# Feed-forward of a decoder layer: load order, place of h's scale and of the first rounding

## Chip, cores and metric

One core of a Trainium2 chip runs the whole decoder layer as one program. The metric is the device time in microseconds of one execution; the kernel before takes 1389.32 us (median of three runs, 1388.57 to 1391.53).

## What is computed

The layer takes x (16 sequences, 224 rows, 512 columns) and adds three sublayers in turn: self-attention, cross-attention and a feed-forward. The change is in the feed-forward alone, whose weights are ternary and whose activations are rounded to 8 bits with one scale per row:

```python
def _act_quant(x):
    scale = 127.0 / jnp.clip(jnp.max(jnp.abs(x), axis=-1, keepdims=True), 1e-05)
    xq = jnp.clip(jnp.round(x * scale), -128.0, 127.0) / scale
...
gate = jax.nn.silu(_bitlinear(x, w_gate))      # 512 -> 2048
up = _bitlinear(x, w_up)                       # 512 -> 2048
return _bitlinear(gate * up, w_down)           # 2048 -> 512
...
x = x + _L0_ffn_ref(_layernorm(x, axis=-1), L0_ffn_w_gate, L0_ffn_w_up, L0_ffn_w_down)
```

## The kernel before

The 3584 rows are cut into NT = 28 tiles of 128 rows. Each engine runs its own program, a function `body(i)` for i from -1 to 28, and works in it on several tiles at once: on tile i ("here"), on the end of tile i-1 ("before"), on the turned input of tile i+1 ("ahead") and on the norm of tile i+2 ("ahead2"). `whole_run` writes bodies -1, 0 and 1 out, loops over pairs of bodies, and writes the last ones out. Order on an engine is the order of the code; between engines only semaphores count.

The work of a tile: VectorE takes the statistics of its rows (`statistics`, bn_stats, then `aggregate`) from the buffer `tile_x` (`x_in` in the code); GpSimd makes the reciprocal standard deviation out of seven small operations (`reciprocal_std`); VectorE normalises to y (`normalise`), takes its largest value and its scales (`largest_y`, `unit_y`, `scales_y`). ScalarE rounds y (`round_y`), VectorE makes it int8 (`quantise_y`), TensorE turns it (`turn_y`), and ScalarE copies it to `y_t`. TensorE then does four chunks of gate and up (`gate_up`, each 4 + 4 matmuls of 512 columns); ScalarE applies `silu` to each chunk, VectorE multiplies with up (`inner`) and takes the largest value of the chunk (`largest`). From the four maxima VectorE makes h's scale (`largest_h`, `unit_h`, `scales_h`). One body later ScalarE rounds h in two halves (`round_h`), VectorE makes int8 of each (`quantise_h`), TensorE turns each (`turn_h`), ScalarE copies each, TensorE does 16 matmuls (`down`), and VectorE adds the rows read a second time (`residual`, from `x_res`, to `x_out`), which SyncE's DMA queue stores.

TensorE's order in a body is gate and up of chunks 0, 1 and 2, `turn_h` of the first half, `turn_y`, `turn_h` of the second half, gate and up of chunk 3, `down`. Two waits tie its third chunk to the others: `gate_up` of chunk c needs `silu` and `inner` of the chunk two before it, since there are two PSUM buffers each. VectorE's order ends with the scales and then the residual of tile i-1.

Of the kernel before, what the change touches and what calls it, by code (L numbers as in the profile page):

```python
# [1603 lines left out]
NT = B * S // P  # L1604
# [5 lines left out]
def feed_forward(nc, x2, w_ternary, w_mean, tile_norm, first, out):  # L1610
# [7 lines left out]
    with ExitStack() as ctx:  # L1618
# [6 lines left out]
        def sem(name):  # L1625
            return ctx.enter_context(nc.semaphore("ff_" + name))
# [3 lines left out]
        x_in, y, bn, mean_var, rstd, rs_tmp, newton = tile_norm  # L1630
# [27 lines left out]
        x_loaded = [sem(f"x_loaded{n}") for n in range(2)]  # L1658
# [5 lines left out]
        y_ready = sem("y_ready")  # L1664
# [20 lines left out]
        def whole_run(engine, body):  # L1685

            body(-1)
            body(0)
            body(1)
            with engine.Fori(1, NT // 2 - 1) as j:  # L1690
                body(2 * j, parity=0)
                body(2 * j + 1, parity=1)
            body(NT - 2)
            body(NT - 1)
            body(NT)

        def load_count(i, p):
            return 16 * (i // 2 + 1) if isinstance(i, int) else 8 * i + (16 - 8 * p)
# [1 line left out]
        def tile_rows(tensor, i):  # L1700
            return tensor[bass.ds(i * P, P), :]

        def stages(i, parity):

            p = i % 2 if parity is None else parity
            return (p, *(parity is not None or 0 <= i + n < NT for n in (-1, 0, 1, 2)))

        @block.sync
        def _(sp):

            sp.dma_start(x_in[0][:], tile_rows(x2, 2)).then_inc(x_loaded[0], 16)

            for n in range(2):
                sp.wait_ge(first.signs_stored[n], 16 * (B // 2))
                sp.wait_ge(first.x2_stored[n], 16 * (B // 2))

            def body(i, parity=None):
                p, before, here, ahead, ahead2 = stages(i, parity)
                if here:
                    if parity is not None or i >= 2:  # L1720
                        sp.wait_ge(out_ready, i - 1)
                    sp.dma_start(x_res[p][:], tile_rows(x2, i)).then_inc(res_loaded[p], 16)
                if here and ahead2 and not (parity is None and i == 0):
                    sp.wait_ge(y_ready, i)
                    sp.dma_start(x_in[p][:], tile_rows(x2, i + 2)).then_inc(x_loaded[p], 16)
                if parity is None and i == 0:
                    sp.dma_start(down_w[:], w_ternary[:, 2 * D:3 * D].rearrange("(c p) n -> p c n", p=128)
                                 ).then_inc(down_w_loaded, 16)
                if before:
                    sp.wait_ge(out_ready, i)  # L1730
                    sp.dma_start(tile_rows(out, i - 1), x_out[1 - p][:]).then_inc(out_stored[1 - p], 16)

            whole_run(sp, body)
            sp.wait_ge(out_stored[0], 16 * (NT // 2))
            sp.wait_ge(out_stored[1], 16 * (NT // 2))
# [19 lines left out]
        @block.scalar  # L1755
        def _(act):
            nc.scalar.activation(warm[:], round_bias[:], ACT.Silu)

            def unpacked(pairs, chunks):

                return pairs.bitcast(I8).rearrange("p (c n r) -> p c r n", c=chunks, r=2)

            def round_y(i):

                act.wait_ge(scale_y_ready, i + 1)
                nc.scalar.activation(y_round[:], y[:], ACT.Identity, bias=round_bias[:], scale=scale_y[:]
                                     ).then_inc(y_rounded, 1)

            def round_h(i, p, n):

                act.wait_ge(scale_h_ready, i + 1)
                nc.scalar.activation(h_round[:, n * 1024:(n + 1) * 1024], h[p][:, n * 1024:(n + 1) * 1024],
                                     ACT.Identity, bias=round_bias[:], scale=scale_h[:]).then_inc(h_rounded, 1)

            def silu(i, p, c):
                if c == 0:
                    act.wait_ge(scales_y_ready, i + 1)
                act.wait_ge(gate_filled, 4 * i + c + 1)
                if not (isinstance(i, int) and 4 * i + c < 2):
                    act.wait_ge(h_ready, 4 * i + c - 1)  # L1780
                nc.scalar.activation(gate[c % 2][:], gate_psum[c % 2][:], ACT.Silu, scale=scale_gate[p][:]
                                     ).then_inc(gate_ready, 1)

            def turn_y(i, p):
                act.wait_ge(y_turned, i + 1)
                nc.scalar.copy(y_t[p][:].rearrange("p (c r) n -> p c r n", r=2), unpacked(yt_psum[:, 0:D // 2], KC // 2)
                               ).then_inc(y_t_ready, 1)

            def turn_h(i, n):
                act.wait_ge(h_turned, 2 * i + n + 1)  # L1790
                nc.scalar.copy(h_t[:, 8 * n:8 * n + 8, :].rearrange("p (c r) n -> p c r n", r=2),  # L1791
                               unpacked(ht_psum[n][:, 0:512], 4)).then_inc(h_t_ready, 1)

            def body(i, parity=None):
                p, before, here, ahead, ahead2 = stages(i, parity)
                if here:
                    silu(i, p, 0)
                if before:
                    round_h(i - 1, 1 - p, 0)
                if ahead and not (parity is None and i == -1):  # L1800
                    round_y(i + 1)
                if before:
                    round_h(i - 1, 1 - p, 1)
                if here:
                    silu(i, p, 1)
                    silu(i, p, 2)
                if before:
                    turn_h(i - 1, 0)
                    turn_h(i - 1, 1)
                if ahead and not (parity is None and i == -1):  # L1810
                    turn_y(i + 1, 1 - p)
                if here:
                    silu(i, p, 3)

            whole_run(act, body)

        @block.vector
        def _(dve):
# [53 lines left out]
            def largest_h(i):  # L1872
                dve.wait_ge(max_ready, 4 * i + 4)
                nc.vector.tensor_reduce(h_top[:], h_max[:], AX_X, ALU.max).then_inc(h_step, 1)

            def unit_h(i):
                dve.wait_ge(h_step, 2 * i + 1)
                nc.vector.tensor_scalar(h_unit[:], h_top[:], TINY, 1.0 / QMAX, ALU.max, ALU.mult).then_inc(h_step, 1)

            def scales_h(i, p):  # L1880

                dve.wait_ge(h_step, 2 * i + 2)
                nc.vector.reciprocal(scale_h[:], h_unit[:]).then_inc(scale_h_ready, 1)
                nc.vector.tensor_tensor(scale_down[p][:], h_unit[:], w_mean[:, 2:3], ALU.mult)
# [14 lines left out]
            def body(i, parity=None):  # L1899
                p, before, here, ahead, ahead2 = stages(i, parity)  # L1900
                if here:
                    inner(i, p, 0)
                if before:
                    quantise_h(i - 1, 0)
                if here:
                    largest(i, p, 0)
                if ahead and not (parity is None and i == -1):
                    quantise_y(i + 1)
                if before:
                    quantise_h(i - 1, 1)  # L1910
                if here:
                    inner(i, p, 1)
                if ahead2:
                    statistics(i + 2, p)
                if here:
                    largest(i, p, 1)
                if ahead2:
                    dve.wait_ge(bn_step, i + 2)
                if here:
                    inner(i, p, 2)  # L1920
                if ahead2 and here:
                    aggregate(p)
                if here:
                    largest(i, p, 2)
                    inner(i, p, 3)
                if ahead2 and not here:
                    aggregate(p)
                if here:
                    largest(i, p, 3)

                if ahead2:
                    normalise(i + 2, p)
                if here:
                    largest_h(i)
                if ahead2:
                    largest_y(i + 2)
                if here:
                    unit_h(i)
                if ahead2:
                    unit_y(i + 2)  # L1940
                if here:
                    scales_h(i, p)
                if ahead2:
                    scales_y(i + 2, p)
                if before:
                    residual(i - 1, 1 - p)
# [238 lines left out]
```

## Time and profile before

| | us |
|---|---|
| median of three runs | 1389.32 |
| lowest, highest | 1388.57, 1391.53 |
| profiled execution, its own time | 1391.16 |
| its span, first to last instruction | 1389.4 |
| TensorE busy in the span | 1351.6 |
| VectorE busy | 1020.1 |
| ScalarE busy | 787.5 |
| GpSimd busy | 429.5 |

The feed-forward's first matmul is at 1063.64 us of the span and its last instruction of VectorE at 1385.01, so the stage is some 325 us. Busy times are means over three stages with different limits; what the change touches has to be read from the stage itself. A busy TensorE is not one at its peak, since the ends of matmuls are modelled: starts of the same matmul in consecutive tiles measure it better.

### The profile page before, as it was taken

How to read it: one execution, taken by the hardware profiler on the slowest of the kernel's cores; microseconds unless marked ns; L12 is line 12 of the kernel's file. 1: busy time of each engine (PE TensorE's matmuls, PEld its weight loads, DVE VectorE, ACT ScalarE, POOL GpSimd, SP SyncE).
4: the chain of work that ended last, by engine and by line, in shares of the span. 5: the costliest groups of instructions: out<-in, count | busy, mean ns of one | idle time of the engine just before them, and what ended most of it. 6: DMA issues, size and time to landing. Idle time of an engine off the chain costs nothing. (4 is left out here: it accounts for less than half of the span.)

```text
span 1389.4 us, 30471 instructions
## 1 busy us (share of the span) xinstructions
PE 1351.6 (97%) x10298; PEld 1066.2 (77%) x10298; DVE 1020.1 (73%) x2986; ACT 787.5 (57%) x2043; POOL 429.5 (31%) x731
## 2 busy tenths in 40 slices
PE   6999999999999999899999999999998999999998
PEld 5788888888888887699999999999995444444443
DVE  6666666666766666587777676776766889898986
ACT  4566666666666666543443444433442777776665
POOL 4666666666666665210000000010001111111110
PEclk9899999999999999999999999999999999999999
DMA  7222222211122224186566655566546122212121
GB/s 228 73 64 64 63 62 62 62 62 62 62 62 63 64 63 160 58 241 191 187 200 216 197 171 182 191 213 194 175 150 220 46 75 75 76 68 68 68 68 46
DMA packets 73643, 161.71 MB, mean 116 GB/s; under 512 B 4768, under 2 KB 11408, under 8 KB 73584
## 3 DMA queue, kind: packets, MB, share of 16 engines
q1 hardware_dynamic: 73584, 160.94, 36.5%
q8 instruction: 34, 0.56, 0.2%
q14 instruction: 25, 0.20, 0.0%
HBM read 132.61 MB, written 28.31 MB: 116 GB/s over the span
## 5 line engine op out<-in xcount | busy, mean ns | idle before, releaser
L388 ACT ACTIVATE sa_probs<-sa_scores,sa_neg_max 112x224 f32<-112x224 f32 x256 | 116.4, 455 | 62.1 <-DVE sa_neg_max L561 62.1
L561 DVE CUSTOM_DVE_ANT_0 sa_scores<-sa_scores,sa_mask 112x224 f32<-112x224 f32 (+1 forms) x512 | 151.5, 365 | 0.0
L304 POOL TENSOR_TENSOR sa_probs<-sa_probs,sa_rsums 112x896 f32<-112x896 f32 x64 | 107.6, 1682 | 110.8 <-DVE sa_rsums L567 110.8
L571 DVE COPY sa_probs_t<-sa_turned 112x336 f32<-112x336 f32 x128 | 64.2, 501 | 86.5 <-PE sa_turned L774 86.5
L43 POOL TENSOR_TENSOR rs_tmp<-mean_var,newton 112x2 f32<-112x2 f32 x31 | 8.2, 263 | 371.1 <-DVE mean_var L1374 371.1
L1501 PE MATMUL ca_bank<-ca_pt_hi,ca_ctx_hi 125*128 125x224 f32 x384 | 105.2, 274 | 1.5 <-DVE ca_pt_lo L1420 1.5
L1501 PE MATMUL ca_bank<-ca_pt_lo,ca_ctx_hi 125*128 125x224 f32 x384 | 105.2, 274 | 0.0
L1501 PE MATMUL ca_bank<-ca_pt_hi,ca_ctx_lo 125*128 125x224 f32 x384 | 105.2, 274 | 0.0
L294 POOL TENSOR_TENSOR sa_swapped<-sa_swapped,sa_sin 128x448 f32<-128x448 f32 x64 | 74.9, 1170 | 92.3 <-DVE sa_swapped L551 92.3
L2003 PE MATMUL ff_down_psum<-ff_down_w,ff_h_t 128*128 128x512 bf16 x448 | 103.0, 384 | 0.3 <-ACT ff_h_t L1791 0.3
L43 POOL TENSOR_TENSOR tile_tmp<-tile_mean_var,tile_newton 128x1 f32<-128x1 f32 x28 | 5.4, 191 | 300.2 <-DVE tile_mean_var L1825 249.0
L774 PE MATMUL sa_turned<-identity,sa_probs 112*112 112x112 f32 x768 | 95.0, 259 | 2.1 <-DVE sa_probs_t L571 1.9
L391 ACT ACTIVATE sa_probs<-sa_scores,sa_neg_max 112x112 f32<-112x112 f32 x256 | 92.8, 363 | 0.0
L774 PEld LDWEIGHTS sa_turned<-identity,sa_probs 112*112 112x112 f32 x768 | 80.1, 133 | 15.5 <-issue 2.7
L1501 PE MATMUL ca_bank<-ca_ctx_t_hi,ca_qt_hi 128*112 128x376 f32 (+1 forms) x256 | 85.4, 333 | 1.1 <-DVE ca_qt_lo L1395 1.1
L2003 PEld LDWEIGHTS ff_down_psum<-ff_down_w,ff_h_t 128*128 128x128 bf16 x448 | 44.2, 99 | 54.3 <-issue 2.7
L1501 PE MATMUL ca_bank<-ca_ctx_t_hi,ca_qt_lo 128*112 128x376 f32 (+1 forms) x256 | 85.5, 334 | 0.0
L1501 PE MATMUL ca_bank<-ca_ctx_t_lo,ca_qt_hi 128*112 128x376 f32 (+1 forms) x256 | 85.5, 334 | 0.0
L1209 ACT CAST ca_ut_hi<-ca_bank 128x448 fp32r<-128x448 f32 x32 | 17.1, 535 | 110.7 <-PE ca_bank L1501 110.7
L1869 DVE TENSOR_REDUCE ff_h_max<-ff_h 128x1 f32<-128x512 f32 x112 | 76.2, 680 | 1.1
L296 POOL TENSOR_TENSOR sa_qk<-sa_swapped,sa_rope_sum 128x448 f32<-128x448 f32 x64 | 74.0, 1157 | 5.0
L1501 PEld LDWEIGHTS ca_bank<-ca_pt_hi,ca_ctx_hi 125*128 125x128 f32 x384 | 73.7, 192 | 1.6 <-DVE ca_pt_lo L1420 1.6
(221 smaller groups left out, 4143.8 us busy)
## 6 DMA issues: line engine op xcount, KB each, us to landing
early<-in_context_t SPq DMA_DIRECT2D x32, 750.0 KB, 7.5
early<-in_context SPq DMA_DIRECT2D x32, 750.0 KB
x<-x_out SPq DMA_DIRECT2D x32, 448.0 KB, 4.2
sa_w_raw<-in_w_pieces SPq DMA_DIRECT2D x16, 768.0 KB, 6.6
ca_w_piece<-in_w_pieces SPq DMA_DIRECT2D x16, 768.0 KB, 5.0
sa_x_res<-in_x SPq DMA_DIRECT2D x16, 448.0 KB, 5.0
x_in<-x SPq DMA_DIRECT2D x16, 448.0 KB, 5.6
ca_x_res<-x SPq DMA_DIRECT2D x16, 448.0 KB, 8.6
```

The lines of the kernel that those rows point to most:

```text
L294: nc.gpsimd.tensor_tensor(swapped[c % 2][:], swapped[c % 2][:], sin[:], ALU.mult).then_inc(rope_product, 1)
L296: nc.gpsimd.tensor_tensor(qk[p][c][:].rearrange("p n s -> p (n s)"), swapped[c % 2][:], rope_sum[c % 2][:], ALU.add).then_inc(qk_ready, 1)
L304: nc.gpsimd.tensor_tensor(probs[gp][:, :, 0:2 * T], probs[gp][:, :, 0:2 * T], late, ALU.mult)
L388: nc.scalar.activation(probs[gp][:, h, 0:2 * T], scores[0:T, h, 0:2 * T], ACT.Exp, scale=-1.0, bias=neg_max[gp][:, G + h:G + h + 1], accum ...
L391: last = nc.scalar.activation(probs[gp][:, h, 2 * T:3 * T], scores[0:T, h, 2 * T:3 * T], ACT.Exp, scale=-1.0, bias=neg_max[gp][:, h:h + 1] ...
L561: last = nc.vector.tensor_tensor_reduce(block, block, rows, -1.0, -MASKED, ALU.add, ALU.min, neg_max[gp][:, n:n + 1])
L571: nc.vector.tensor_copy(probs_t[gp][:, h, :], turned[1][0:T, 0:3 * T]).then_inc(turned_dve, 1)
L774: last = nc.tensor.transpose(turned[h % 2][0:T, n * T:(n + 1) * T], probs[gp][:, h, at:at + T], identity[0:T, 0:T])
L1209: nc.scalar.copy(target[:, 2 * n:2 * n + 2, :], bank[source[n]][:, 0:2 * S].rearrange("p (c q) -> p c q", c=2)).then_inc(ready, 1)
L1501: last = mm(out, left(i, c), right(j, c), start=(c == 0 and k == 0), stop=(c == chunks - 1 and k == 2))
L1869: nc.vector.tensor_reduce(h_max[:, c:c + 1], h[p][:, c * 512:(c + 1) * 512], AX_X, ALU.max, apply_absolute_value=True).then_inc(max_ready, 1)
L2003: last = mm(down_psum[:], h_t[:, k, :], down_w[:, k, :], start=(k == 0), stop=(k == FC - 1))
```

## The change

Four places of the feed-forward are edited. In the loop of `whole_run` one pair of bodies fewer is looped and two more are written out at the end. In SyncE's body the load of `x_in` fetches tile i+3 into the other buffer, behind the wait that tile i+1 is normalised; before, it fetched tile i+2. In ScalarE's body the first rounding of h of tile i-1 stands ahead of `silu` of tile i's first chunk. In VectorE's body the three functions of h's scale stand directly behind the last `largest`, and the norm's functions behind them; before, the two series alternated.

```diff
             body(-1)
             body(0)
             body(1)
-            with engine.Fori(1, NT // 2 - 1) as j:
+            with engine.Fori(1, NT // 2 - 2) as j:
                 body(2 * j, parity=0)
                 body(2 * j + 1, parity=1)
-            body(NT - 2)
-            body(NT - 1)
-            body(NT)
+            for i in range(NT - 4, NT + 1):
+                body(i)
 
         def load_count(i, p):
             return 16 * (i // 2 + 1) if isinstance(i, int) else 8 * i + (16 - 8 * p)
@@ -1720,9 +1719,9 @@
                     if parity is not None or i >= 2:
                         sp.wait_ge(out_ready, i - 1)
                     sp.dma_start(x_res[p][:], tile_rows(x2, i)).then_inc(res_loaded[p], 16)
-                if here and ahead2 and not (parity is None and i == 0):
-                    sp.wait_ge(y_ready, i)
-                    sp.dma_start(x_in[p][:], tile_rows(x2, i + 2)).then_inc(x_loaded[p], 16)
+                if here and (parity is not None or i + 3 < NT):
+                    sp.wait_ge(y_ready, i + 1)
+                    sp.dma_start(x_in[1 - p][:], tile_rows(x2, i + 3)).then_inc(x_loaded[1 - p], 16)
                 if parity is None and i == 0:
                     sp.dma_start(down_w[:], w_ternary[:, 2 * D:3 * D].rearrange("(c p) n -> p c n", p=128)
                                  ).then_inc(down_w_loaded, 16)
@@ -1793,10 +1792,10 @@
 
             def body(i, parity=None):
                 p, before, here, ahead, ahead2 = stages(i, parity)
+                if before:
+                    round_h(i - 1, 1 - p, 0)
                 if here:
                     silu(i, p, 0)
-                if before:
-                    round_h(i - 1, 1 - p, 0)
                 if ahead and not (parity is None and i == -1):
                     round_y(i + 1)
                 if before:
@@ -1927,20 +1926,13 @@
                     aggregate(p)
                 if here:
                     largest(i, p, 3)
-
+                    largest_h(i)
+                    unit_h(i)
+                    scales_h(i, p)
                 if ahead2:
                     normalise(i + 2, p)
-                if here:
-                    largest_h(i)
-                if ahead2:
                     largest_y(i + 2)
-                if here:
-                    unit_h(i)
-                if ahead2:
                     unit_y(i + 2)
-                if here:
-                    scales_h(i, p)
-                if ahead2:
                     scales_y(i + 2, p)
                 if before:
                     residual(i - 1, 1 - p)

```

On the DMA queue, one turn of the loop's first body. `ff_x_res` and `tile_x` are the rows of the residual and of the norm, `ff_x_out` the result; the digit is the buffer. Before:

```order
L1722 ISA [waits ff_out_ready]
L1722 DMA ff_x_res0<-x2 128x512
L1725 ISA [waits ff_y_ready]
L1725 DMA tile_x0<-x2 128x512
L1731 ISA [waits ff_out_ready]
L1731 DMA out<-ff_x_out1 128x512
```

And in the changed kernel:

```order
L1721 ISA [waits ff_out_ready]
L1721 DMA ff_x_res0<-x2 128x512
L1723 REGISTER_ALU
L1724 ISA [waits ff_y_ready]
L1724 DMA tile_x1<-x2 128x512
L1730 ISA [waits ff_out_ready]
L1730 DMA out<-ff_x_out1 128x512
```

The issues stand in the same order; what the load fetches is one tile further ahead, and it goes to the other buffer.

On VectorE, from the last maximum of a tile's h in the loop to the residual (`ff_h_top`, `ff_h_unit`, `ff_scale_h`, `ff_scale_down` are h's scale, `tile_y` and the `ft_y` names the norm of tile i+2). Before:

```order
L1869 TENSOR_REDUCE ff_h_max<-ff_h 128x1
L1830 TENSOR_SCALAR tile_y<-tile_x,tile_mean_var,tile_rstd 128x512
L1874 TENSOR_REDUCE ff_h_top<-ff_h_max 128x1
L1836 TENSOR_REDUCE ft_y_max<-tile_y 128x1
L1877 ISA
L1878 TENSOR_SCALAR ff_h_unit<-ff_h_top 128x1
L1839 ISA
L1840 TENSOR_SCALAR ft_y_unit<-ft_y_max 128x1
L1882 REGISTER_ALU
L1883 RECIPROCAL ff_scale_h<-ff_h_unit 128x1
L1884 TENSOR_TENSOR ff_scale_down<-ff_h_unit,w_mean 128x1
```

And in the changed kernel:

```order
L1868 TENSOR_REDUCE ff_h_max<-ff_h 128x1
L1873 TENSOR_REDUCE ff_h_top<-ff_h_max 128x1
L1876 ISA
L1877 TENSOR_SCALAR ff_h_unit<-ff_h_top 128x1
L1881 REGISTER_ALU
L1882 RECIPROCAL ff_scale_h<-ff_h_unit 128x1
L1883 TENSOR_TENSOR ff_scale_down<-ff_h_unit,w_mean 128x1
L1829 TENSOR_SCALAR tile_y<-tile_x,tile_mean_var,tile_rstd 128x512
L1835 TENSOR_REDUCE ft_y_max<-tile_y 128x1
L1838 ISA
L1839 TENSOR_SCALAR ft_y_unit<-ft_y_max 128x1
L1843 REGISTER_ALU
```

The scale of h no longer stands behind the normalisation and the maximum of y, and each of its steps now has the step that it waits for directly in front of it.

## Rows read from the trace of the kernel before

**Rows 1.** Stretch by stretch: us, busy us (instructions) by engine, clock, DMA.

```profile
1097.00:1365.40 268.40, 265.79 (x1393) 126.11 (x1392) 241.23 (x578) 186.87 (x240) 39.27 (x162) 1.00 0.21 69
```

**Rows 2.** Waits in the feed-forward stage: us in total, times, longest.

```profile
DVE tile_bn L1822 <- DMA tile_x<-x: 18.4, 24, 0.9
```

**Rows 3.** Timeline of TensorE, one tile: start, us, instructions.

```profile
1219.81 1.03 PE L1976 MATMUL ff_gate_psum<-ft_inner_w,ft_y_t 128*128 128x512 bf16 x4
...
1224.99 0.39 PE L1991 MATMUL ff_ht_psum<-ft_ones,ff_h_q 128*128 128x128 bf16 x4
1225.21 0.28 PE L1959 MATMUL ff_yt_psum<-ft_ones,ft_rows 128*128 128x128 bf16 x2
1225.53 0.40 PE L1991 MATMUL ff_ht_psum<-ft_ones,ff_h_q 128*128 128x128 bf16 x4
1225.76 1.03 PE L1976 MATMUL ff_gate_psum<-early,ft_y_t 128*128 128x512 bf16 x4
...
1230.94 1.03 PE L1976 MATMUL ff_gate_psum<-ft_inner_w,ff_y_t 128*128 128x512 bf16 x4
```

**Rows 4.** Timeline of VectorE, the same tile and the next.

```profile
1221.47 0.16 DVE L1883 RECIPROCAL ff_scale_h<-ff_h_unit 128x1 f32<-128x1 f32 x1
...
1221.90 0.75 DVE L1896 SCALAR_TENSOR_TENSOR ff_x_out<-ff_down_psum,ff_scale_down,ff_x_res 128x512 f32<-128x512 f32 x1
1222.58 0.75 DVE L1863 SCALAR_TENSOR_TENSOR ff_h<-ff_up_psum,ft_scale_up,ff_gate 128x512 f32<-128x512 f32 x1
...
1224.78 0.69 DVE L1888 TENSOR_SCALAR ff_h_q<-ff_h_round 128x1024 int8<-128x1024 f32 x1
...
1226.90 0.69 DVE L1822 BATCH_NORM_STATS2 tile_bn<-tile_x 128x6 f32<-128x512 f32 x1 [0.77 <-DMA tile_x<-x]
...
1230.25 0.69 DVE L1869 TENSOR_REDUCE ff_h_max<-ff_h 128x1 f32<-128x512 f32 x1
1231.29 0.55 DVE L1830 TENSOR_SCALAR tile_y<-tile_x,tile_mean_var,tile_rstd 128x512 f32<-128x512 f32 x1 [0.35 <-POOL tile_rstd L1746]
...
1233.17 0.75 DVE L1896 SCALAR_TENSOR_TENSOR ff_x_out<-ff_down_psum,ff_scale_down,ff_x_res 128x512 f32<-128x512 f32 x1
```

**Rows 5.** Timeline of the DMA queue, issues of the same tile.

```profile
1222.68 0.36 SPq L1731 DMA_DIRECT2D out<-ff_x_out  x1
...
1224.11 0.33 SPq L1725 DMA_DIRECT2D tile_x<-x  x1
```

**Rows 6.** TensorE, first gate matmuls of tile 3 and of tile 27.

```profile
1096.90 1.03 PE L1976 MATMUL ff_gate_psum<-ft_inner_w,ff_y_t 128*128 128x512 bf16 x4
...
1365.47 1.03 PE L1976 MATMUL ff_gate_psum<-ft_inner_w,ff_y_t 128*128 128x512 bf16 x4
```

**Rows 7.** VectorE in the last tile, where scales follow without other work.

```profile
1367.45 0.75 DVE L1863 SCALAR_TENSOR_TENSOR ff_h<-ff_up_psum,ff_scale_up,ff_gate 128x512 f32<-128x512 f32 x1 [0.94 <-PE ff_up_psum L1982]
...
1374.40 0.69 DVE L1869 TENSOR_REDUCE ff_h_max<-ff_h 128x1 f32<-128x512 f32 x1
1375.12 0.16 DVE L1874 TENSOR_REDUCE ff_h_top<-ff_h_max 128x1 f32<-128x4 f32 x1
...
1375.58 0.14 DVE L1884 TENSOR_TENSOR ff_scale_down<-ff_h_unit,w_mean 128x1 f32<-128x1 f32 x1
```

**Rows 8.** VectorE at the first tile: normalise to the next large instruction.

```profile
1066.71 0.55 DVE L1830 TENSOR_SCALAR tile_y<-tile_x,tile_mean_var,tile_rstd 128x512 f32<-128x512 f32 x1 [2.30 <-POOL tile_rstd L1746]
...
1068.40 0.74 DVE L1863 SCALAR_TENSOR_TENSOR ff_h<-ff_up_psum,ft_scale_up,ff_gate 128x512 f32<-128x512 f32 x1
```

**Rows 9.** ScalarE: gate of tile 1; gate and second rounding in the loop.

```profile
1073.22 0.69 ACT L1781 ACTIVATE ff_gate<-ff_gate_psum,ff_scale_gate 128x512 f32<-128x512 f32 x1 [1.09 <-PE ff_gate_psum L1976]
...
1220.95 0.69 ACT L1781 ACTIVATE ff_gate<-ff_gate_psum,ft_scale_gate 128x512 f32<-128x512 f32 x1 [3.33 <-PE ff_gate_psum L1976]
...
1223.52 1.23 ACT L1772 ACTIVATE ff_h_round<-ff_h,ft_round_bias,ff_scale_h 128x1024 f32<-128x1024 f32 x1
```

**Rows 10.** TensorE in tile 1: the second turning of h.

```profile
1080.50 0.40 PE L1991 MATMUL ff_ht_psum<-ft_ones,ff_h_q 128*128 128x128 bf16 x4 [0.62 <-DVE ff_h_q L1888]
```

**Rows 11.** DMA issues of the stage: KB, us from issue to landing.

```profile
ff_down_w<-w_ternary SPq DMA_DIRECT2D x1, 2048.0 KB, 8.4
```

## The prediction, made before the changed kernel ran

> **What bounds the kernel now.** I read the feed-forward stage first by stretches, then by waits, then one tile on each engine. The windows show TensorE busy for 265.79 of 268.40 us at a granted clock of 1.00 [rows 1]: it is nearly the bound, and its clock (1.00, the 2.4 GHz level) has nothing to give. The starts of the same matmul say how nearly. From tile 3's first gate matmul to tile 27's are 1365.47 - 1096.90 = 268.57 us [rows 6], so 24 tiles take 11.19 us each. The work between is on the timeline [rows 3]: 5.18 us from the first gate matmul to the turning of h, 0.22 us for that turning, 0.23 us for the other half, and 5.18 us from the fourth chunk to the next tile. Turning y has two instructions instead of four and so is put at 0.12, an estimate from the 0.22. Sum 10.93 us. The difference, 0.26 us a tile, is a hole between the turning of y (1225.21) and that of h's second half (1225.53, where 1225.33 would have done).
>
> Who makes the hole? The second turning waits for VectorE's second int8 of h, which starts at 1224.78 and takes 0.69 us [rows 4]. VectorE is itself late: the list of waits has it 24 times, 18.4 us in total, waiting for `tile_x` [rows 2]. In the tile shown that is 0.77 us ahead of the statistics (1226.90), and a further 0.35 us is lost ahead of the normalisation (1231.29), which waits for GpSimd [rows 4]. The load was issued late. The residual starts at 1221.90 [rows 4], the queue then issues the store at 1222.68, the rows of the residual, and the load of `tile_x` at 1224.11 [rows 5]; it lands for 1226.90, 2.79 us later. From there VectorE needs until 1233.17 for its next residual [rows 4]. So residual, store, load, statistics, residual is a ring of 1233.17 - 1221.90 = 11.27 us, and the mean of 11.19 us is this ring's. TensorE waits because the ring is longer than its own 10.93.
>
> **The load, three tiles ahead.** It is issued at the same place of the queue, 1.43 us after the store, but what it brings is wanted one body later: some 11 us of slack where there were -0.77. Its new wait (tile i+1 normalised) is satisfied: a normalisation starts 1233.17 - 1231.29 = 1.88 us ahead of the residual that the queue has waited for by then [rows 4]. So nothing behind that wait is held, in the loop. The 0.77 us on VectorE goes, and the ring is open. Queue, bytes and number of transfers are unchanged.
>
> **The order on VectorE.** Before, it went from the last maximum (1230.25) to the residual (1233.17) in 2.92 us, with 0.35 us of waiting in it [rows 4]. The new order is priced from places where the steps stand alone: 0.72 us from the last maximum to `ff_h_top`, 0.46 us over the next three steps [rows 7], 0.07 us to what follows (an estimate, half the 0.15 of one of these steps, since it waits for none of them), and 1.69 us from a normalisation to the large instruction behind its scales [rows 8]. For the loop's register instructions I add 0.10 (an estimate: a guess of half a step, bounded by 0 and by doubling all steps, +0.92 for six of 0.15). Sum 3.04, so +0.12 us; GpSimd's wait of 0.35 is covered by h's steps and is in the comparison. VectorE's own period is then 11.27 - 0.77 + 0.12 = 10.62 us, below TensorE's 10.93. It has 0.31 us a tile to spare and catches up until it waits for TensorE at the first `inner`.
>
> From the Trainium skill, "VectorE: DVE Perf Modes", section "The DRAIN you can't avoid": a semaphore between chained operations costs nothing extra. By it the order would be free and VectorE's period 10.50; the 0.46 us over three steps of one to four elements says that steps which wait for each other stand 0.15 us apart, so the trace and not the rule is in my sum. TensorE bounds by either.
>
> **Does the hole close?** In the last tile `inner` had to wait for TensorE and began 1367.45 - 1365.47 = 1.98 us behind the first gate matmul [rows 6, 7]. In the loop it now begins 1222.58 - 1219.81 = 2.77 behind it [rows 3, 4]. From `inner` to the second int8 are 2.20 us, and 0.69 for itself: 1.98 + 2.20 + 0.69 = 4.87, with 0.06 to TensorE's start 4.93. TensorE arrives there at 5.18 + 0.22 + 0.12 = 5.52. The hole closes with 0.59 us to spare.
>
> **The first rounding on ScalarE.** The first `silu` starts 1.14 us behind the gate matmul, and the second rounding 2.57 us later [rows 3, 9], with the first rounding (about 1.15, a rounding's 1.23 less its overlap) in between. In the new order h's scale is ready about 0.5 us ahead of the gate matmul (`inner` at 1.98, less 0.68 for the residual, less 1.69, 0.10, and 0.07 for `scale_down`, comes to -0.56), the first rounding ends before `silu` could start, and the second rounding starts 1.14 + 2.57 - 1.15 = 2.56 behind the gate matmul and ends at 3.79. VectorE asks for it at 4.18. Nothing is gained directly by this edit, and nothing lost: the cover is 0.4 us.
>
> **Ends of the stage.** Tile 1 starts without the load's wait. There `silu` of its first chunk ran at 1073.22 in idle time [rows 9]; now it stands behind the first rounding, +0.69 at most on the way to the turning at 1080.50 [rows 10], and against it h's scale comes forward by about a normalisation and a maximum of y, 1.2 us. I put this at 0, bounds -0.5 and +0.5, once. The down weights (8.4 us [rows 11]) are now issued behind a wait for the normalisation at 1066.71 + 0.55 [rows 8]: they land about 1076.5, and are first used after 1080.50. The last tile has no such load and keeps its course. Five bodies written out in place of three run the same instructions: 0.
>
> **Sum.** 24 tiles x 0.26 = 6.3 us. The profiled execution took 1391.16 us, 1.84 above the median, and would take 1384.9; against the median of 1389.32 this is **1383.0**. No more can come, since TensorE then has no hole in the loop: bounds 0 and -6.8.
>
> **The rivals.**
> - TensorE bounds, as above: 1383.0, own range 1381.8 to 1385.0. Chance 0.74.
> - VectorE stays the bound. Its dependent steps, doubled by half (+0.46 of the bound of 0.92), make 11.08 us a tile: 0.11 x 24 = 2.6 us, so 1386.7. For: its slack is only 0.31 us; against: it has 0.31 and the steps are priced from rows. Chance 0.12.
> - The load doesn't come in time although it is asked for earlier, because its buffer is not free: no change, 1389.3. Against: the normalisation is over (1231.29 + 0.55) before the residual starts. The Trainium skill, "Perfetto Trace Analysis", section "Optimization Strategy", has it that a repeating gap can mean too few buffers; by that two buffers would leave the wait. Chance 0.08.
> - Slower: ScalarE's new order stops TensorE. Its third chunk needs `silu` of the first, 3.45 us behind the first gate matmul (two thirds of 5.18). With h's scale ready when it is now, 1221.47 + 0.16, so at +1.82 [rows 4], rounding (1.15) and `silu` (0.69) end at +3.66: 0.2 us a tile, 24 x 0.2 = 4.8 us, 1394.1. It decides if the scale is later than +1.6; I expect -0.5. Chance 0.06.
>
> The range 1381.5 to 1387.0 holds the first, most of the second, and the spread of the runs (1388.57 to 1391.53). About 0.2%, 2.8 us, is what a measurement of this kernel can tell from no change: the first case and half of the second lie beyond (0.82), the slower one is 0.06, the rest 0.12.
>
> **What would show it.** Right: VectorE's wait for `tile_x` gone, first gate matmuls 10.93 us apart, no wait at the second turning, VectorE's idle time moved ahead of the first `inner`, with TensorE as its releaser; the first rounding ahead of the gate matmul. Wrong: gate matmuls over 11.0 us apart; VectorE without idle time (second case); `tile_x` still in the list (third); TensorE waiting at its third chunk for `silu` (fourth); a granted clock below 1.00 in the loop, 1% of which would cost 2.6 us.

## The result

The changed kernel took 1382.03 us (median of five executions, 1380.28 to 1383.41); the kernel before, on the same chip, 1390.37 (1388.57 to 1393.08, five). The ratio is 0.9932, 95% interval 0.9921 to 0.9944: 9.4 us faster, 7.8 to 11. A second comparison, below, gives 0.9937 (0.9923 to 0.9951), 8.8 us. Forecast were 6.3 us with a range down to 1381.5 from a median of 1389.32. The measured median lies in that range, but against the 1389.32 of the forecast the ratio makes 1379.9, and the largest gain that I had allowed, 6.8 us, was passed: 1379.9 lies below the 1381.5 at which the range ends. The direction and the loop were right; the stage's two ends were not.

Two of the waits of the changed kernel between 1097 and 1355 us of its span (us in total, times, longest); left out are GpSimd's, idle for most of the stage, and two of ScalarE's for TensorE:

```profile
...
ACT ff_h_round L1771 <- DVE ff_scale_h L1882: 48.7, 23, 2.1
...
DVE ff_h L1862 <- ACT ff_gate L1780: 9.1, 23, 0.4
```

VectorE's wait for `tile_x`, 18.4 us before [rows 2], is gone, the wait for GpSimd too, and no row has TensorE waiting. ScalarE now waits for h's scale: the rounding stands at the head of its body and takes the wait that `silu` had. The windows of the same stretch (us, busy us and instructions of TensorE, its weight loads, VectorE, ScalarE, GpSimd, then the granted clock):

```profile
1097.00:1355.00 258.00, 258.00 (x1375) 124.33 (x1374) 242.42 (x562) 190.80 (x239) 38.88 (x161) 1.00 0.21 71
```

TensorE is busy for 258.00 of 258.00 us, where 265.79 of 268.40 stood [rows 1]. The first gate matmuls of tiles 3 and 27, and one turn of the loop between:

```profile
1095.25 1.03 PE L1968 MATMUL ff_gate_psum<-ft_inner_w,ff_y_t 128*128 128x512 bf16 x4
...
1340.63 0.39 PE L1983 MATMUL ff_ht_psum<-ft_ones,ff_h_q 128*128 128x128 bf16 x4
1340.86 0.28 PE L1951 MATMUL ff_yt_psum<-ft_ones,ft_rows 128*128 128x128 bf16 x2
1340.97 0.39 PE L1983 MATMUL ff_ht_psum<-ft_ones,ff_h_q 128*128 128x128 bf16 x4
1341.19 1.03 PE L1968 MATMUL ff_gate_psum<-early,ff_y_t 128*128 128x512 bf16 x4
...
1357.29 1.03 PE L1968 MATMUL ff_gate_psum<-ft_inner_w,ff_y_t 128*128 128x512 bf16 x4
```

262.04 us for 24 tiles are 10.92 us each, against 268.57 [rows 6]. The turnings follow at 0.23, 0.11 and 0.22 us with nothing between; the work is 10.92 and not 10.93, since turning y takes 0.11 where 0.12 was put. VectorE in the same loop, where [rows 4] stood before:

```profile
1216.79 0.75 DVE L1895 SCALAR_TENSOR_TENSOR ff_x_out<-ff_down_psum,ff_scale_down,ff_x_res 128x512 f32<-128x512 f32 x1
1217.49 0.75 DVE L1862 SCALAR_TENSOR_TENSOR ff_h<-ff_up_psum,ft_scale_up,ff_gate 128x512 f32<-128x512 f32 x1
...
1219.68 0.68 DVE L1887 TENSOR_SCALAR ff_h_q<-ff_h_round 128x1024 int8<-128x1024 f32 x1
...
1220.94 0.68 DVE L1821 BATCH_NORM_STATS2 tile_bn<-tile_x 128x6 f32<-128x512 f32 x1
...
1223.99 0.75 DVE L1862 SCALAR_TENSOR_TENSOR ff_h<-ff_up_psum,ft_scale_up,ff_gate 128x512 f32<-128x512 f32 x1 [0.41 <-ACT ff_gate L1780]
1224.78 0.69 DVE L1868 TENSOR_REDUCE ff_h_max<-ff_h 128x1 f32<-128x512 f32 x1
...
1227.77 0.75 DVE L1895 SCALAR_TENSOR_TENSOR ff_x_out<-ff_down_psum,ff_scale_down,ff_x_res 128x512 f32<-128x512 f32 x1
```

The statistics wait for nothing. From the last maximum (1224.78) to the residual (1227.77) are 2.99 us, forecast 3.04. VectorE's idle 0.41 us stands ahead of the fourth `inner` and its releaser is `silu`, not, as forecast, TensorE ahead of the first; `inner` and the second int8 keep 2.19 us between them (1217.49, 1219.68).

### The profile page after: what moved, and what is told of

Its sections match the earlier page's. It is cut to its first block and busy times, and to the rows that moved or that the text cites. A ratio compares the mean times of both kernels' runs of the same rounds, so it can differ in the third digit from the quotient of the medians.

```text
span 1378.5 us, 30418 instructions
## 1 busy us (share of the span) xinstructions
PE 1343.5 (97%) x10298; PEld 1063.3 (77%) x10298; DVE 1025.6 (74%) x2986; ACT 793.5 (58%) x2043; POOL 428.8 (31%) x731
## 5 line engine op out<-in xcount | busy, mean ns | idle before, releaser
L1771 ACT ACTIVATE ff_h_round<-ff_h,ft_round_bias,ff_scale_h 128x1024 f32<-128x1024 f32 x56 | 69.1, 1235 | 60.6 <-DVE ff_scale_h L1882 60.6
L774 PEld LDWEIGHTS sa_turned<-identity,sa_probs 112*112 112x112 f32 x768 | 80.1, 133 | 16.8 <-DVE sa_probs_t L571 2.9
```

Of the source, the lines that this page charges most:

```text
L774: last = nc.tensor.transpose(turned[h % 2][0:T, n * T:(n + 1) * T], probs[gp][:, h, at:at + T], identity[0:T, 0:T])
```

## Where the gain lies

The profiles of this study divide well at three instants: the first gate matmuls of tiles 1, 3 and 27, and the last residual. Each line is a mean over profiles of the kernel named; a fall is a stretch in which TensorE's granted clock is at 0.50, its lower level of 1.2 GHz.

| stretch, us | before (4 profiles) | changed (4) | difference |
|---|---|---|---|
| program start to the feed-forward's first matmul | 1063.96 | 1063.13 | -0.8 |
| tile 0 | 8.35 | 8.41 | +0.1 |
| tile 1 | 14.85 (13.80, 15.21, 15.22, 15.15) | 13.51 (13.50 to 13.51) | -1.3 |
| tile 2 | 11.10 | 10.98 | -0.1 |
| tiles 3 to 26 | 267.67 (267.32 to 268.57) | 261.99 (261.82 to 262.04) | -5.7 |
| tile 27's first gate matmul to the last residual | 19.54 (all) | 18.28 (17.85, 17.86, 17.86, 19.54) | -1.3 |
| last residual to the end | 4.34 (4.31 to 4.39) | 3.37 (3.34 to 3.40) | -1.0 |

The first line is the same code in both, and ran from 1060.6 to 1065.2 us over the changed kernel's four profiles: its 0.8 is taken as chance. The rest sums to 9.3. The loop gives 5.7, a little less than forecast, because the one profile that I had (268.57) was the slowest of four. The surplus is at the ends: 1.3 in tile 1, 1.3 in the last tile, 1.0 behind it. The last of these is a store, the one in the last tile is the clock, and tile 1 is mostly the clock: 0.3 of its 1.3 us is shorter holes, since its one profile of before without a fall still has 13.80 us against 13.51. The kernel before in its second profile (e8_before_again), TensorE in tile 1:

```profile
1077.80 1.04 PE L1982 MATMUL ff_up_psum<-early,ff_y_t 128*128 128x512 bf16 x4 [0.99 <-DVE ff_h L1863]
...
1079.81 0.28 PE L1959 MATMUL ff_yt_psum<-ft_ones,ft_rows 128*128 128x128 bf16 x2 [0.53 <-DVE ft_rows L1855]
1080.72 0.61 PE L1991 MATMUL ff_ht_psum<-ft_ones,ff_h_q 128*128 128x128 bf16 x4 [0.62 <-DVE ff_h_q L1888]
1081.12 1.91 PE L1976 MATMUL ff_gate_psum<-early,ff_y_t 128*128 128x512 bf16 x4
1082.83 1.42 PE L1982 MATMUL ff_up_psum<-early,ff_y_t 128*128 128x512 bf16 x4
```

and its windows over the same time:

```profile
1079.00:1082.00 3.00, 1.85 (x13) 0.95 (x12) 2.79 (x6) 3.00 (x5) 0.00 (x0) 0.70 0.00 0
1082.00:1086.00 4.00, 4.00 (x16) 1.65 (x15) 3.50 (x7) 1.97 (x3) 1.71 (x7) 0.80 0.00 0
```

Three holes (0.99, 0.53, 0.62 us), and then the four gate matmuls stand 1.71 us long instead of 0.86: granted clock 0.70 and 0.80 as means of these windows, and 0.50 in the microsecond from 1081.20 to 1082.20. In the first profile, the one before the prediction, the same holes in tile 1 left the clock at 1.00 (0.87 us from the gate to the up matmuls), so tile 1 did not show that this price existed. Its last tile did, as the line from 1379.57 below shows, and I had not read it. The changed kernel has 1.56 us in one hole, for `silu`, then 0.19 and 0.32:

```profile
1076.00 1.04 PE L1968 MATMUL ff_gate_psum<-early,ff_y_t 128*128 128x512 bf16 x4 [1.56 <-ACT ff_gate L1780]
1076.88 1.03 PE L1974 MATMUL ff_up_psum<-early,ff_y_t 128*128 128x512 bf16 x4
...
1078.32 0.29 PE L1951 MATMUL ff_yt_psum<-ft_ones,ft_rows 128*128 128x128 bf16 x2 [0.19 <-DVE ft_rows L1854]
1078.92 0.40 PE L1983 MATMUL ff_ht_psum<-ft_ones,ff_h_q 128*128 128x128 bf16 x4 [0.32 <-DVE ff_h_q L1887]
1079.15 1.03 PE L1968 MATMUL ff_gate_psum<-early,ff_y_t 128*128 128x512 bf16 x4
1080.02 1.03 PE L1974 MATMUL ff_up_psum<-early,ff_y_t 128*128 128x512 bf16 x4
```

and no fall in any of its profiles. In the last tile both kernels wait 1.54, 0.48 and 0.31 us; before, the last 16 matmuls then took 5.30 us, changed 3.61 in three profiles of four. The first line is from the profile that the prediction was made from; its granted clock is 0.50 from 1380.50 to 1382.50. The second is from the changed kernel's first:

```profile
1379.57 5.30 PE L2003 MATMUL ff_down_psum<-ff_down_w,ff_h_t 128*128 128x512 bf16 x16 [0.31 <-ACT ff_h_t L1791]
```

```profile
1371.39 3.61 PE L1995 MATMUL ff_down_psum<-ff_down_w,ff_h_t 128*128 128x512 bf16 x16 [0.31 <-ACT ff_h_t L1790]
```

The last store, in the DMA view of the last 5 us of each span (queue and packets; issue, KB, us to landing). Before:

```profile
q14 instruction: 1, 0.01, 0.4%
out<-ff_x_out SPq DMA_DIRECT2D x1, 256.0 KB, 3.1
```

Changed:

```profile
out<-ff_x_out SPq DMA_DIRECT2D x1, 256.0 KB, 2.1
```

The store lands 1.0 us sooner, and the instruction queue's packet is not there. All four profiles of the kernel before have the packet and 3.0 to 3.1 us; the changed kernel and the loop shape alone have neither. In the loop the same store of 256 KB lands in 2.0 us in both kernels, so it is the 3.1 that is unusual.

## The experiments

All start from the changed kernel and take parts back, so all have its loop shape, unless said otherwise. A ratio is the time over that of the kernel before on the same chip, with its 95% interval; runs whose name ends in "look", and e11 and e12, are single executions with a profile.

**e1_unroll**: all but the loop shape taken back.

```diff
-            with engine.Fori(1, NT // 2 - 1) as j:
+            with engine.Fori(1, NT // 2 - 2) as j:
...
+            for i in range(NT - 4, NT + 1):
+                body(i)
```

> Only the shape of the loop is changed: one looped pair fewer, two bodies more written out; load, rounding and scale as in the kernel before. Both theories expect no change in the loop: first gate matmuls of tile 3 and tile 27 268.6 us apart (11.19 a tile). Theory A (what the changed kernel won beyond its 6.5 us in the loop is chance of single executions: the clock in the last tile and the stages ahead): ratio 1.000, and its executions scatter by 2 to 4 us. Theory B (the longer written-out end is worth something by itself in the last tiles): last tile, from its first gate matmul to the end of the span, near 21.2 us instead of 23.9, ratio 0.998.

Ratio 0.9993 (0.9984 to 1.0002), medians 1390.12 and 1391.19. The loop is 267.91 us, tile 1 15.18, the last tile has its fall. But from the last residual to the end are 3.38 us against 4.39: theory B was right to the extent of 1.0 us and wrong about the rest. The interval reaches from 2.2 us faster to 0.3 slower, so the 1.0 us rests on the profiles. **e15_unroll_look**, the same kernel:

> The kernel of e1_unroll, a second profile. The end behind the residual is 3.3 to 3.4 us (the loop shape), from the last down matmuls to the residual 5.4 us if the fall goes with the unmoved orders and 3.75 if it is chance; tile 1 15.2 us.

3.30 us, 267.20, tile 1 15.15, and the fall again.

**e2_load**: the load alone.

```diff
-                if here and ahead2 and not (parity is None and i == 0):
-                    sp.wait_ge(y_ready, i)
-                    sp.dma_start(x_in[p][:], tile_rows(x2, i + 2)).then_inc(x_loaded[p], 16)
+                if here and (parity is not None or i + 3 < NT):
+                    sp.wait_ge(y_ready, i + 1)
+                    sp.dma_start(x_in[1 - p][:], tile_rows(x2, i + 3)).then_inc(x_loaded[1 - p], 16)
```

> Only the load is three tiles ahead (with the new loop shape); rounding and scale as before. Ring theory (residual, store, load, statistics, residual sets the period before): the loop closes as with the whole change, gate matmuls of tile 3 and 27 262.0 us apart, no wait for tile_x, gain 6.5 us, ratio 0.9953. Order theory (the place of h's scale is needed to close the hole): the hole stays in part, 265 us or more, gain under 4 us.

Ratio 0.9966 (0.9953 to 0.9979), 4.7 us. The loop is 263.74 us, 10.99 a tile: between the two theories, and steady to 0.01 us a tile. The ring is open, and a second one shows. ScalarE:

```profile
1219.65 0.69 ACT L1780 ACTIVATE ff_gate<-ff_gate_psum,ft_scale_gate 128x512 f32<-128x512 f32 x1 [3.30 <-PE ff_gate_psum L1975]
1220.24 1.23 ACT L1771 ACTIVATE ff_h_round<-ff_h,ft_round_bias,ff_scale_h 128x1024 f32<-128x1024 f32 x1
1221.37 0.80 ACT L1765 ACTIVATE ft_rows<-tile_y,ft_round_bias,ft_scale_y 128x512 f32<-128x512 f32 x1
1222.08 1.23 ACT L1771 ACTIVATE ff_h_round<-ff_h,ft_round_bias,ff_scale_h 128x1024 f32<-128x1024 f32 x1
```

VectorE and TensorE:

```profile
1223.34 0.69 DVE L1887 TENSOR_SCALAR ff_h_q<-ff_h_round 128x1024 int8<-128x1024 f32 x1 [0.21 <-ACT ff_h_round L1771]
```

```profile
1218.51 1.03 PE L1975 MATMUL ff_gate_psum<-ft_inner_w,ft_y_t 128*128 128x512 bf16 x4
...
1224.09 0.40 PE L1990 MATMUL ff_ht_psum<-ft_ones,ff_h_q 128*128 128x128 bf16 x4
```

From the gate matmul (1218.51) `silu` starts 1.14 us later, then without a gap come the first rounding, that of y and the second, and VectorE waits 0.21 us for it ahead of its second int8 (1223.34). TensorE turns at 5.58 us behind the gate matmul, where it could at 5.51: 0.07 us a tile, 1.7 us over the loop. While `silu` stands ahead of the rounding, h's scale can come as early as it likes.

**e3_scale_order**: h's scale on VectorE alone.

```diff
                 if here:
                     largest(i, p, 3)
+                    largest_h(i)
+                    unit_h(i)
+                    scales_h(i, p)
                 if ahead2:
                     normalise(i + 2, p)
```

> Only h's scale directly behind its last maximum on VectorE; load two tiles ahead and rounding as before. Ring theory: the ring gets 0.12 to 0.25 us longer, less what the wait for the reciprocal covered: 11.3 to 11.4 us a tile, 271 to 274 us from tile 3 to 27, ratio 1.002 to 1.004 (3 to 5 us slower). Order theory: the second rounding starts earlier and the hole shrinks: under 268 us, faster by 1 to 4 us.

Ratio 1.0003 (0.9991 to 1.0014). The loop is 270.22 us, 11.26 a tile: 0.11 longer than the mean of 267.67 / 24 = 11.15, and the wait for `tile_x` is still there, 16.8 us in 23 times. So, by this one profile, the order costs 0.1 us a tile while the first ring stands, 2.6 us in all: the direction of the ring theory, but below its 11.3 to 11.4 us a tile. The comparison (0.4 us slower, from 1.3 faster to 1.9 slower) does not show it and does not exclude it: 2.6 us less the 1.0 of the store lies in the interval. The steps themselves can be read: in the changed kernel `ff_h_top`, `ff_h_unit` and `ff_scale_h` start at 1214.58, 1214.77 and 1214.96, 0.19 us apart, while in e2_load, where the steps alternate with the norm's, one small step follows the other after 0.12 us or less (1219.11, 1219.22, 1219.32). The Trainium skill ("VectorE: DVE Perf Modes", "The DRAIN you can't avoid") has it that a semaphore between chained operations costs nothing extra, by which the order would be free; the 0.19 us steps and the 0.11 us a tile do not agree.

**e4_after_again**: the changed kernel, on the chip of the three above.

> The changed kernel once more, on this chip and beside the others. Theory A (chance): ratio between 0.993 and 0.996, loop 262.0 us, last tile 21 to 24 us by the clock granted in it, executions 2 to 3 us apart with the clock. Theory B (all of 9.4 us is the change): ratio 0.9932 again, last tile 21.2 us, feed-forward begins 1.3 us earlier than in the kernel before.

Ratio 0.9937 (0.9923 to 0.9951); loop 262.04, tile 1 13.51, last tile without fall. The gain of 9 us is real, and its executions lie from 1378.53 to 1384.69, the lowest with a mean clock of 0.999, the highest with 0.993.

**e5_load_round**: load and rounding, h's scale as before.

```diff
+                if before:
+                    round_h(i - 1, 1 - p, 0)
                 if here:
                     silu(i, p, 0)
-                if before:
-                    round_h(i - 1, 1 - p, 0)
```

> Load three tiles ahead and the first rounding ahead of the gate; h's scale alternating with the norm as before. Theory of the second ring (with the load alone, TensorE's 0.07 us hole is the path gate matmul, silu, first rounding, rounding of y, second rounding, int8, turning: taking silu out of it closes the hole): loop 262.0 us from tile 3 to 27 (10.92 a tile), 1.7 us better than the load alone, and VectorE's order is then worth nothing in the loop. Rival (the place of h's scale closed it): 263.7 us as with the load alone. In tile 1 TensorE's third chunk waits longer than in the changed kernel, by about the 1.1 us by which the scale is later: tile 1 at 14 us or more. Ratio 0.995 to 0.9965.

Ratio 1.0005 (0.9994 to 1.0015), loop 270.58 us, 11.27 a tile: both theories fell. Without the scale's move the rounding's move takes back all that the load gives in the loop. ScalarE, and VectorE in the same turn:

```profile
1210.74 1.24 ACT L1771 ACTIVATE ff_h_round<-ff_h,ft_round_bias,ff_scale_h 128x1024 f32<-128x1024 f32 x1 [3.68 <-DVE ff_scale_h L1882]
1211.89 0.67 ACT L1780 ACTIVATE ff_gate<-ff_gate_psum,ff_scale_gate 128x512 f32<-128x512 f32 x1
```

```profile
1210.54 0.16 DVE L1882 RECIPROCAL ff_scale_h<-ff_h_unit 128x1 f32<-128x1 f32 x1
...
1211.03 0.75 DVE L1895 SCALAR_TENSOR_TENSOR ff_x_out<-ff_down_psum,ff_scale_down,ff_x_res 128x512 f32<-128x512 f32 x1
1212.59 0.75 DVE L1862 SCALAR_TENSOR_TENSOR ff_h<-ff_up_psum,ff_scale_up,ff_gate 128x512 f32<-128x512 f32 x1 [0.81 <-ACT ff_gate L1780]
...
1223.89 0.75 DVE L1862 SCALAR_TENSOR_TENSOR ff_h<-ff_up_psum,ft_scale_up,ff_gate 128x512 f32<-128x512 f32 x1 [0.95 <-ACT ff_gate L1780]
```

h's scale (1210.54) releases the rounding, `silu` comes behind it, and VectorE, done with the residual, stands 0.81 us idle ahead of its first `inner` (1212.59) for that `silu`. The next first `inner` is at 1223.89: a third ring of 11.30 us (`inner`, scale, rounding, `silu`, `inner`), longer than TensorE's work. It runs through VectorE, which is why I missed it when I asked only whether TensorE's third chunk would be late.

**e6_load_scale**: load and h's scale, `silu` first on ScalarE.

> Load three tiles ahead and h's scale directly behind its last maximum; silu of the first chunk ahead of the first rounding as before. Second-ring theory: the hole of 0.07 us stays, 263.7 us from tile 3 to 27 (10.99 a tile), since silu waits for TensorE and the roundings stand behind it. Rival: 262.0 us. Ratio 0.995 to 0.997.

Ratio 0.9941 (0.9929 to 0.9954), loop 263.74, as the load alone: the second ring is untouched, as expected. It measured better than e2_load with the same loop, by 2.3 us from median to median and 3.5 by the ratios, and below the 0.995 to 0.997 expected; tile 1 is 14.97 against 15.14, and the last tile has no fall where e2_load had one (1.7 us). The intervals touch.

**e7_warm**: the changed kernel with twelve extra matmuls whose results nobody reads.

```diff
+                    if parity is None and i == 1:
+                        for k in range(6):
+                            mm(down_psum[:], y_t[p][:, 0, :], inner_weights(0, 0, 0), start=True, stop=True)
                     gate_up(i, p, 2)
+                if parity is None and i == NT:
+                    pe.wait_ge(gate_ready, 4 * NT - 1)
+                    for k in range(6):
+                        mm(gate_psum[0][:], y_t[1][:, 0, :], inner_weights(0, 0, 0), start=True, stop=True)
```

> The changed kernel with twelve extra matmuls whose results nobody reads: six in tile 1 ahead of the third chunk, where TensorE waits 1.56 us for silu, six in the last body ahead of the last turning, where it waits 1.54 us. The output is the same. Theory of the clock (part of the gain beyond the loop, and the scatter of 2 to 6 us between executions, is whether TensorE's clock falls to its lower level around its idle places in tile 1 and in the last tile, 1.3 to 1.7 us each time): no fall there any more, the executions closer together, median 0.5 to 2 us below the changed kernel's, ratio 0.992 to 0.9935. Rival (the scatter is not the clock of these places): ratio 0.9935 to 0.994, as the changed kernel, or up to 0.3 us slower for each six.

Ratio 0.9933 (0.9920 to 0.9945), median 1382.06, lowest to highest 1381.60 to 1383.39, all five at a mean clock of 0.996. The interval covers both expectations. The executions did lie closer together than the changed kernel's, but no lower: tile 1 13.52 and the last tile 21.2, without falls, as the changed kernel has in most profiles anyway.

**e8_before_again**: the kernel before, old loop shape.

> The kernel before once more, unchanged: the measure of chance. Ratio 1.000 within 0.001. Theory of the clock: its loop is again 268 to 269 us; what differs between this profile and the first one of the same kernel lies in stretches with a granted clock below 1.00 (tile 1, the last tile, the stages ahead), up to 3 us in all.

Ratio 0.9998 (0.9989 to 1.0007). Loop 267.42, tile 1 15.21 (the fall shown above), last tile 23.85. **e13_before_look** and **e14_before_look**, the same kernel:

> The kernel before, a third profile. If the clock's fall in the last tile goes with the unmoved orders: 23.8 us from the last tile's first gate matmul to the end of the span (5.4 from the last down matmuls to the residual). If it is chance, 22.2 (3.75). The end behind the residual is 4.3 to 4.4 us again, since the loop shape is the old one. Tile 1: 13.8 us, or 15.2 with the fall there.

> The kernel before, a fourth profile; the same readings as e13_before_look.

Both: 5.43 us from the last down matmuls to the residual (the fall), 4.31 and 4.33 behind it, tile 1 15.22 and 15.15, loop 267.38 and 267.32.

**e9_load_warm**: e2_load with the six extra matmuls of the last body alone.

> The load alone three tiles ahead (as e2_load), with six extra matmuls in the last body where TensorE waits 1.54 us for the last int8; nobody reads their result. Theory of the clock in the last tile (its fall to 0.50 costs 1.7 us in all four profiled kernels in which neither the rounding nor the scale was moved): no fall in the profile, last tile from its first gate matmul to the end 21.2 us instead of 22.87, median 1.7 us below e2_load's 1386.05, ratio near 0.9954. Rival (chance, or a fall that the extra matmuls do not prevent): 22.9 us, ratio 0.9966.

Ratio 0.9954 (0.9938 to 0.9971), median 1385.05. The last tile took 21.2 us, with no fall; the median fell by 1.0 of the 1.7 us expected, within the intervals. TensorE there, with the six extra matmuls ahead of the turning:

```profile
1370.42 1.46 PE L2014 MATMUL ff_gate_psum<-ft_inner_w,ff_y_t 128*128 128x512 bf16 x6
...
1373.72 3.61 PE L2002 MATMUL ff_down_psum<-ff_down_w,ff_h_t 128*128 128x512 bf16 x16 [0.31 <-ACT ff_h_t L1790]
```

**e10_best**: the changed kernel, `silu` first in tile 1 alone, and the six extra matmuls in the last body.

```diff
+                first = parity is None and i == 1
+                if first:
+                    silu(i, p, 0)
                 if before:
                     round_h(i - 1, 1 - p, 0)
-                if here:
+                if here and not first:
                     silu(i, p, 0)
```

> The changed kernel, with silu of the first chunk ahead of the rounding in tile 1 alone (as before there), and the six extra matmuls in the last body. Worked out from the timelines: tile 1 from 13.51 to about 13.3 us if its clock holds, 14.7 if it falls there; loop 262.0 us; last tile 21.2 us. Ratio 0.9925 to 0.9935 if this is worth anything beside the changed kernel's 0.9932 to 0.9937; at or above 0.9937 if not.

Ratio 0.9938 (0.9921 to 0.9955): not better. Tile 1 took 14.97 us with the clock's fall, against 13.51. This is the cleanest reading of tile 1: one instruction's place changes its holes from 1.56, 0.19 and 0.32 to 1.26, 0.27 and 0.32 us, and the fall comes:

```profile
1075.83 1.04 PE L1977 MATMUL ff_up_psum<-early,ff_y_t 128*128 128x512 bf16 x4 [1.26 <-DVE ff_h L1865]
...
1077.36 0.28 PE L1954 MATMUL ff_yt_psum<-ft_ones,ft_rows 128*128 128x128 bf16 x2 [0.27 <-DVE ft_rows L1857]
1077.97 0.61 PE L1986 MATMUL ff_ht_psum<-ft_ones,ff_h_q 128*128 128x128 bf16 x4 [0.32 <-DVE ff_h_q L1890]
1078.37 1.91 PE L1971 MATMUL ff_gate_psum<-early,ff_y_t 128*128 128x512 bf16 x4
```

**e11_load_again**, **e12_after_third**, **e16_after_look**: known kernels profiled once more, for the last tile.

> The kernel of e2_load again, one look. If the fall of the clock in the last tile goes with the kernel: again 22.9 us from the last tile's first gate matmul to the end, and a granted clock near 0.66 in its last stretch. If it is chance: 21.2 us in about half of such looks.

> The changed kernel, a third profile, one look. If the fall in the last tile goes with the kernel: 21.2 us again. If it is chance: 22.9 us in about half of such looks. Loop 262.0 us, tile 1 13.5 us.

> The changed kernel, a fourth profile. If the last tile's clock is safe with the moved orders: 21.2 us from its first gate matmul to the end. If it is chance, 22.9 in some of such looks. Tile 1 13.5 us, the end behind the residual 3.3 to 3.4 us.

The load alone had no fall this time (21.24 us); the changed kernel had none in e12 (21.20) and one in e16 (22.90). So the fall in the last tile is not tied to the kernel. With neither order moved it came in 7 of 8 profiles (before 4, loop shape 2, load alone 1 of 2), with one or both moved in 1 of 7, with the extra matmuls in none of 3. The odds changed; why they did is open, since TensorE's course in the last tile is the same to 0.01 us in all of them.

No kernel of the study beats the changed one by more than its interval.

## Why the prediction was wrong

- **The first ring** (residual, store, load, statistics, residual) was right: e2_load removes the wait, and its loop is 4.2 us shorter than e1_unroll's (263.74, 267.91). Of its 4.7 us against the kernel before, 1.0 belongs to the loop shape. The load is issued 1.50 us behind the store (forecast 1.43), with its wait satisfied; its slack is some 10 us and not 11, since a load issued at 1219.06 lands in 2.9 us and is wanted at 1231.88. The Trainium skill ("Perfetto Trace Analysis", "Optimization Strategy") has it that a repeating gap can mean too few buffers. Here the wait went with two buffers as before: the load was asked for a tile later than its buffer came free.
- **"Nothing is gained directly by this edit, and nothing lost"**, on the first rounding, was wrong. The working held only for load and scale and rounding together. With load and scale but not rounding, the loop stays at 10.99 us: the rounding's move is worth 1.7 us of it. I had priced the path from `inner` to the int8 (4.93 against 5.52) and the new ScalarE order, but never the old ScalarE order at the new pace. In e2_load's rows above it is 1.14 us to `silu`, 2.43 to the second rounding, 1.26 to the int8 and 0.75 to the turning: 5.58, against 5.51.
- **The order on VectorE** was right in size: 2.99 us measured for 3.04, and e3_scale_order 0.11 us a tile for 0.12. What I called only a cost is the condition of the rounding's move: e5_load_round, without it, is at 11.27 us a tile.
- **The slower rival** had its edit right (rounding ahead of `silu` with the scale as it was) and its path and price wrong: 0.2 us through TensorE's third chunk forecast, 0.35 us over TensorE's 10.92 measured, through VectorE's first `inner`. It didn't decide, since the scale did move: in the changed kernel the rounding starts 0.2 us ahead of the gate matmul (1215.16, 1215.35), where I had put the scale 0.56 us ahead.
- **"Ends of the stage", put at 0 with bounds of 0.5 us**, is the step that failed the range. Three terms were missing. Tile 1: the holes moved and the clock's fall with them, -1.3 us on the mean; the third chunk does wait 1.56 us for `silu`, which I had not seen either. The last store: -1.0 us with the loop shape, which I had put at 0 as "the same instructions". The last tile: -1.3 us on the mean of four profiles, where I had written "keeps its course"; TensorE's course was kept, its clock was not. This last price could have been read before: in the profile that I predicted from, the last 16 matmuls took 5.30 us where the same 16 of the tile ahead took 3.62.
- **"No more can come"** followed from the loop alone, and so the lower bound was too high by 2 to 3 us.
- **The base.** One profile of before stood for the loop with 268.57 us; three more gave 267.3 to 267.4. The 6.3 us should have been 5.7, as measured.
- **Two sums** are slightly off and change nothing: 24 x 0.26 is 6.2 and not 6.3, and the first case and half of the second make 0.80 and not 0.82.

## What to carry to other kernels

When a wait is removed, follow every ring again at the new period, the untouched orders too: here a ring of 11.19 us hid one of 10.99, and the edit that cures that one makes a ring of 11.3 unless a third edit goes with it. Such edits must be timed together as well as alone. Read the ends of a stage as carefully as its loop, and read them from more than one execution: a hole of a microsecond there can cost as much again in TensorE's clock.

## What the runs showed of the hardware

- TensorE's clock fell behind three holes of 0.99, 0.53 and 0.62 us (2.1 in all), or 1.26, 0.27 and 0.32, in 11 of the 12 profiles with `silu` first in tile 1, for about 1.4 us of lost time. It did not in 6 of 6 with the rounding first: the changed kernel's four, with a first hole of 1.56 to 1.79 us, e7_warm, where extra matmuls left 0.27 of it, and e5_load_round with 2.79 us:

```profile
1077.20 1.04 PE L1975 MATMUL ff_gate_psum<-early,ff_y_t 128*128 128x512 bf16 x4 [2.79 <-ACT ff_gate L1780]
1078.08 1.03 PE L1981 MATMUL ff_up_psum<-early,ff_y_t 128*128 128x512 bf16 x4
...
1080.35 1.03 PE L1975 MATMUL ff_gate_psum<-early,ff_y_t 128*128 128x512 bf16 x4
```

  So more idle time went with no fall (the gate matmuls at 1077.20 and 1080.35 take 1.03 us alike), and the sum of the holes does not say whether one comes.
- Executions of one kernel differ by 1.8 us (e7_warm) to 7.5 us (before, beside e9_load_warm), the longer ones mostly at a lower mean granted clock. Before had 0.991 to 0.997 in its 58 executions beside e1 to e10, the changed kernel 0.993 to 0.999 in 11.
- The last store landed in 3.0 to 3.1 us in all four profiles with a packet of the instruction queue close by, and in 2.0 to 2.1 in those without. That the packet delays the store was not tried separately; that both go with the loop shape is shown by e1_unroll.
